# Key and query normalisation by a full matmul of means, with both V projections ahead of the first scores

### What is the reference?

```python
def _ln(v, w, b):
    mu = jnp.mean(v, axis=-1, keepdims=True)
    var = jnp.mean(jnp.square(v - mu), axis=-1, keepdims=True)
    return (v - mu) * jax.lax.rsqrt(var + LN_EPS) * w + b
k = (x @ Wk.T).reshape(b, t, h, s)      # h = 16 heads, s = 16
q = (x @ Wq.T).reshape(b, t, h, s)
v = (x @ Wv.T).reshape(b, t, h, s)
k = _ln(k, kln_w, kln_b)
q = _ln(q, qln_w, qln_b)
dot = jnp.einsum('bqhs,bkhs->bhqk', q, k) * scalefactor
...                                      # causal mask, softmax, times v, projection, residual, LayerNorm
```

### Which lines change?

The constants `head_rows` and `head_back` give way to one 128 x 128 matrix, `head_mean`, that holds 1/16 where two channels share a head. One matmul of it per channel chunk writes each channel's head variance straight to that channel, so ln and exp now run over 128 x 576 instead of 128 x 72, and `back` is gone. The result of exp lands in the tile of the keys or queries, and DVE multiplies it by the raw projection, which stays in PSUM; the copy out of PSUM is gone. The orders of the lists change: on the tensor engine the pieces run K0, Q0, K1, Q1 and then both V halves, and then the first scores. Variances run between whole projections. All four key slots of half 0 and the query scaling of half 0 go to DVE; of half 1 two key slots stay on DVE, and two slots and the query scaling go to POOL.

```diff
@@ -80,10 +80,7 @@
     put("center", np.eye(P, dtype=np.float32) - same_head / HD)
     put("ident", np.eye(P, dtype=np.float32))
 
-    row = np.arange(32)
-    put("head_rows", np.concatenate([(row[None, :] % (HPC * EC) == c * HPC + p[:, None] // HD) / HD
-                                     for c in range(EC)], axis=1))
-    put("head_back", np.concatenate([p[:, None] % 32 == c * HPC + p[None, :] // HD for c in range(EC)], axis=1))
+    put("head_mean", same_head / HD)
     put("all_mean", np.full((P, P), 1.0 / E, np.float32))
     put("ones", np.ones((P, P), np.float32))
     put("same_half", (p[:, None] // NX == p[None, :] // NX).astype(np.float32))
...
@@ -179,8 +176,6 @@
         sq = part(tmp, 0, EC, NT)
         sd = part(tmp, EC * NT, EC, NT)
         rs = part(tmp, 2 * EC * NT, EC, NT)
-        hsd = part(tmp, 2 * EC * NT, 4, QT // 2)
-        hrs = part(tmp, 2 * EC * NT + 2 * QT, 4, QT // 2)
         scal = sb("scal", [P, 2, KM])
         xr = sb("xr", [P, 2, EC, TRI * SEQ])
         ssb = part(tmp, 0, 2, HEADS, SEQ)
...
@@ -482,14 +474,12 @@
 
         @block.tensor
         def _(pe):
-            def proj(w, x, half, bank, between=None):
+            def proj(w, x, half, bank):
 
                 for c in range(EC):
                     for k in range(EC):
                         ins = pe.matmul(ps[:, bank + c, 0:HALF], w[:, k, c * P:(c + 1) * P], x[:, k, hs_(half)],
                                         start=(k == 0), stop=(k == EC - 1))
-                    if c == 0 and between:
-                        between()
                 return ins
 
 
...
@@ -532,53 +522,37 @@
                 x = layer_in(layer)
                 w = wa0 if layer == 0 else wa1
 
-                def head_variance(x_, squares, count, buf, half, bank, done):
-
-                    pe.wait_ge(squares, count)
-                    if x_:
-                        pe.wait_ge(s_raw_kept, x_)
-                    for t in range(4):
-                        at = half * HALF + t * QT // 2
-                        for c in range(EC):
-                            ins = pe.matmul(ps[32 * t:32 * t + 32, bank, HALF:HALF + QT // 2],
-                                            C("head_rows")[:, 32 * c:32 * c + 32], buf[:, c, at:at + QT // 2],
-                                            start=(c == 0), stop=(c == EC - 1))
+                def head_variance(squares, half, buf, bank, done):
+
+                    pe.wait_ge(squares, half + 1)
+                    for c in range(EC):
+                        ins = pe.matmul(ps[:, bank + c, 0:HALF], C("head_mean"), buf[:, c, hs_(half)], start=True, stop=True)
                     ins.then_inc(done, 1)
-
-                def back(x_, bank):
-
-                    pe.wait_ge(s_hrs_ready, x_ + 1)
-                    for t in (0, 2, 1, 3):
-                        if t == 1:
-                            pe.wait_ge(s_back_first, 2 * x_ + 2)
-                        for c in range(EC):
-                            at = c * QT + t % 2 * QT // 2
-                            ins = pe.matmul(ps[:, bank + t // 2, at:at + QT // 2],
-                                            C("head_back")[32 * t:32 * t + 32, c * P:(c + 1) * P],
-                                            hrs[32 * t:32 * t + 32, x_], start=True, stop=True)
-                        ins.then_inc(s_back_psum if t % 2 else s_back_first, 1)
 
                 if layer == 0:
                     wk_, wq_, wv_ = wkc[:, 0], wkc[:, 1], w[:, 2]
                     pe.wait_ge(s_w_ready, 2)
                     pe.wait_ge(s_h0_ready, 2)
                     proj(wk_, x, 0, 0).then_inc(s_kraw, 1)
+                    proj(wq_, x, 0, 4).then_inc(s_qraw, 1)
+                    pe.wait_ge(s_ld_cst, 16)
+                    head_variance(s_sq_k, 0, sq, 6, s_kvar)
                     pe.wait_ge(s_h0_ready, 4)
-                    pe.wait_ge(s_ld_cst, 16)
-                    proj(wk_, x, 1, 2, lambda: head_variance(0, s_sq_k, 1, sq, 0, 6, s_kvar)).then_inc(s_kraw, 1)
-                    back(0, 6)
-                    proj(wq_, x, 0, 4, lambda: head_variance(1, s_sq_k, 2, sq, 1, 0, s_kvar)).then_inc(s_qraw, 1)
+                    proj(wk_, x, 1, 2).then_inc(s_kraw, 1)
                     pe.wait_ge(s_khat_ready, 1)
-                    back(1, 0)
+                    head_variance(s_sq_q, 0, sd, 0, s_qvar)
+                    pe.wait_ge(s_hsd_ready, 1)
+                    proj(wq_, x, 1, 6).then_inc(s_qraw, 1)
+                    pe.wait_ge(s_hsd_ready, 2)
+                    head_variance(s_sq_k, 1, sq, 0, s_kvar)
                     pe.wait_ge(s_ld_a0v, 16)
-                    proj(wv_, x, 0, 6, lambda: head_variance(2, s_sq_q, 1, sd, 0, 2, s_qvar)).then_inc(s_vt_psum, 1)
-                    pe.wait_ge(s_khat_ready, 2)
-                    back(2, 2)
+                    pe.wait_ge(s_qhat_ready, 1)
+                    proj(wv_, x, 0, 4).then_inc(s_vt_psum, 1)
+                    pe.wait_ge(s_hsd_ready, 3)
+                    head_variance(s_sq_q, 1, sd, 0, s_qvar)
                     pe.wait_ge(s_vt_ready, 1)
-                    proj(wq_, x, 1, 6).then_inc(s_qraw, 1)
-                    pe.wait_ge(s_qhat_ready, 1)
-                    proj(wv_, x, 1, 2, lambda: head_variance(3, s_sq_q, 2, sd, 1, 4, s_qvar)).then_inc(s_vt_psum, 1)
-                    back(3, 4)
+                    proj(wv_, x, 1, 4).then_inc(s_vt_psum, 1)
+                    pe.wait_ge(s_hsd_ready, 4)
                 else:
                     wq_, wk_, wv_ = w[:, 0], w[:, 1], w[:, 2]
                     pe.wait_ge(s_ld_a1, 16)
...
@@ -594,7 +568,7 @@
 
                 def scores(n, i):
                     if i == 1:
-                        pe.wait_ge(s_vt_ready if layer == 0 else s_qb_ready, 2 + 2 * layer)
+                        pe.wait_ge(s_khat_ready if layer == 0 else s_qb_ready, 2 + 2 * layer)
                     if i == PAIRS // 2 - 1:
                         pe.wait_ge(s_q_ready, 2 * layer + 2)
                     if i == PAIRS // 2:
...
@@ -936,12 +910,8 @@
                 def spread_keys(half, first, last):
 
                     for h in range(first, last):
-                        if layer == 0:
-                            ins = act.activation(kb[:, :, h, hs_(half)], kc[:, :, hs_(half)], ACT.Identity,
-                                                 bias=scal[:, 1, h:h + 1], scale=scal[:, 0, h:h + 1])
-                        else:
-                            ins = act.activation(kb[:, :, h, hs_(half)], kc[:, :, hs_(half)], ACT.Copy,
-                                                 scale=C("head_of")[:, h:h + 1])
+                        ins = act.activation(kb[:, :, h, hs_(half)], kc[:, :, hs_(half)], ACT.Copy,
+                                             scale=C("head_of")[:, h:h + 1])
                     return ins
 
                 def keep_values_t(half, bank):
...
@@ -954,39 +924,26 @@
                         act.wait_ge(raw, half + 1)
                         act.activation(buf[:, :, hs_(half)], ps[:, bank:bank + 2, 0:HALF], ACT.Square).then_inc(done, 1)
 
-                    def head_deviation(x_, psum, half, bank):
+                    def head_deviation(x_, psum, half, bank, buf):
+
                         act.wait_ge(psum, half + 1)
-                        act.activation(hsd[:, x_], ps[:, bank, HALF:HALF + QT // 2], ACT.Ln, bias=C("eps"))\
+                        act.activation(buf[:, :, hs_(half)], ps[:, bank:bank + 2, 0:HALF], ACT.Ln, bias=C("eps"))\
                            .then_inc(s_hsd_ready, 1)
                         act.wait_ge(s_hsd_ready, x_ + 1)
-                        act.activation(hrs[:, x_], hsd[:, x_], ACT.Exp, scale=-0.5).then_inc(s_hrs_ready, 1)
-
-                    def scale_queries(half):
-                        act.wait_ge(s_qhat_ready, half + 1)
-                        act.activation(qt[:, :, hs_(half)], cx[:, :, hs_(half)], ACT.Identity, bias=par_col("qln_b"),
-                                       scale=par_col("qln_w")).then_inc(s_q_ready, 1)
-
-                    act.wait_ge(s_ld_par, 16)
+                        act.activation(buf[:, :, hs_(half)], buf[:, :, hs_(half)], ACT.Exp, scale=-0.5)\
+                           .then_inc(s_hrs_ready, 1)
+
                     act.wait_ge(s_ld_cst, 16)
                     head_square(sq, s_kraw, 0, 0, s_sq_k)
-                    head_deviation(0, s_kvar, 0, 6)
+                    head_square(sd, s_qraw, 0, 4, s_sq_q)
+                    head_deviation(0, s_kvar, 0, 6, kc)
                     head_square(sq, s_kraw, 1, 2, s_sq_k)
-                    act.wait_ge(s_scal_ready, 1)
-                    act.wait_ge(s_khat_ready, 1)
-                    spread_keys(0, 2, 3)
-                    head_deviation(1, s_kvar, 1, 0)
-                    head_square(sd, s_qraw, 0, 4, s_sq_q)
-                    spread_keys(0, 3, 4).then_inc(s_kb_ready, 1)
-                    head_deviation(2, s_qvar, 0, 2)
-                    keep_values_t(0, 6)
```

(65 more changed lines are left out.)

### Where does the old version spend its time?

How to read it: one execution, slowest core, us unless ns; L and a number is a source line. 1 busy time by engine, 2 the same in 40 slices (tenths; PEclk the granted TensorE clock), 3 DMA queues, 4 the chain that set the end, 5 groups by cost and what they waited for, 6 DMA issues and landing times.

```text
span 361.2 us, 6631 instructions
## 1 busy us (share of the span) xinstructions
PE 321.5 (89%) x2561; PEld 270.1 (75%) x2561; DVE 218.1 (60%) x441; ACT 181.6 (50%) x359; POOL 140.1 (39%) x170
## 2 busy tenths in 40 slices
PE   4989979878988797898779999999999899999991
PEld 3866657655554475676479999989999799899971
DVE  0024489641345578654347997866268889974515
ACT  1114566535444485554446666555554556556611
POOL 0000124100000017621257899878866456554400
PEclk9999989999899999579989999999999999999997
DMA  7999900030000000000000000000399993000002
GB/s 250 437 458 405 412 24 3 3 116 2 0 0 0 2 0 2 1 2 3 3 0 0 3 0 2 0 3 2 83 230 225 228 230 72 0 2 3 0 2 65
DMA packets 8606, 29.52 MB, mean 82 GB/s; under 512 B 1600, under 2 KB 2816, under 8 KB 8192
## 3 DMA queue, kind: packets, MB, share of 16 engines
q1 hardware_dynamic: 8576, 29.10, 25.7%
HBM read 28.36 MB, written 0.74 MB: 81 GB/s over the span
## 4 chain that ended last, share of the span: by engine, by line
PE 61%; DVE 18%; DMA 7%; issue 5%; ACT 5%; SPq 1%; POOL 0%; DVEq 0%; ACTq 0%
PE ps L856 19%; PE ps L876 9%; DMA tmp<-fs_dram 5%; PE ps L501 4%; PE ps L489 4%; PE ps L734 3%; DVE into L1638 2%; PE ps L667 2%; PE ps L638 2%; PE ps L519 2%; PE ps L609 2%; DVE h_parts L1622 2%; PE ps L659 2%; PE ps L742 2%; PE ps L556 2%
## 5 line engine op out<-in xcount | busy, mean ns | idle before, releaser
L856 PE MATMUL ps<-parts 128*128 128x288 f32 x768 | 106.4, 299 | 4.6 <-POOL parts L1239 2.2
L856 PEld LDWEIGHTS ps<-parts 128*128 128x128 f32 x768 | 103.9, 190 | 6.2 <-ACT parts L933 4.2
L1233 POOL TENSOR_TENSOR parts<-into,parts 128x256 fp32r<-128x256 f32 x64 | 50.7, 809 | 27.7 <-ACT parts L933 27.4
L876 PE MATMUL ps<-h_parts,parts 128*128 128x288 f32 x384 | 52.9, 297 | 1.2 <-DVE h_parts L1622 0.6
L876 PEld LDWEIGHTS ps<-h_parts,parts 128*128 128x128 f32 x384 | 51.3, 188 | 3.2 <-issue 2.4
L1207 POOL TENSOR_TENSOR xr<-ha,cst 128x216 f32<-128x216 f32 x16 | 9.5, 613 | 81.0 <-ACT ha L949 65.4
L1233 POOL TENSOR_TENSOR parts<-wdown,parts 128x256 fp32r<-128x256 f32 x32 | 28.3, 885 | 24.8 <-ACT parts L933 24.8
L1168 ACT ACTIVATE qt<-ps,bup 128x576 f32<-128x576 f32 x32 | 23.8, 742 | 23.5 <-PE ps L856 23.4
L1622 DVE TENSOR_TENSOR h_parts<-into,h_parts 128x576 fp32r<-128x576 f32 x32 | 28.6, 900 | 11.3 <-ACT h_parts L1153 11.3
L1256 POOL TENSOR_TENSOR into<-qt,hb 128x576 f32<-128x576 f32 x22 | 31.8, 1446 | 7.2 <-ACT hb L1171 7.2
L933 ACT ACTIVATE parts<-into 128x256 fp32r<-128x256 f32 x64 | 26.0, 410 | 6.4 <-PE ps L856 6.4
(11 more groups left out here) (222 smaller groups left out, 517.3 us busy)
## 6 DMA issues: line engine op xcount, KB each, us to landing
tmp<-fs_dram SPq DMA_DIRECT2D x18, 288.0 KB, 11.5
wdown<-wdown_in SPq DMA_DIRECT2D x1, 4096.0 KB, 36.4
big<-patches_in SPq DMA_DIRECT2D x3, 576.0 KB, 8.0
cx<-fs_dram SPq DMA_DIRECT2D x6, 288.0 KB, 10.2
xc<-fs_dram SPq DMA_DIRECT2D x4, 288.0 KB, 11.0
psb<-fs_dram SPq DMA_DIRECT2D x4, 288.0 KB, 12.3
into<-wa_in SPq DMA_DIRECT2D x2, 512.0 KB, 7.8
into<-wa_in SPq DMA_DIRECT2D x1, 1024.0 KB, 4.8
```

The lines of the kernel that those rows point to most:

```text
L856: ins = pe.matmul(ps[:, 4 + 2 * (u % 2) + half, 0:HALF], w_parts[:, u % WS, w_part, k * P:(k + 1) * P], x_part[:, k, hs_(half)], start=(k ...
L876: ins = pe.matmul(ps[:, 2 * half + c, 0:HALF], w_parts[:, (WU + p) % WS, w_part, c * P:(c + 1) * P], h_parts[:, p % HS, h_part, hs_(half)] ...
L1233: pool.tensor_tensor(w_parts[:, u % WS, 1], w_, w_parts[:, u % WS, 0].bitcast(F32), ALU.subtract)\
```

### How fast was the old version?

| | us |
|---|---|
| time, median of 3 runs | 363.18 (361.84 to 363.2) |
| the profiled execution, its own time | 363.47 |
| its span in the trace | 361.2 |
| PE busy | 321.5 (89%) |
| PEld busy | 270.1 (75%) |
| DVE busy | 218.1 (60%) |
| ACT busy | 181.6 (50%) |
| POOL busy | 140.1 (39%) |

### What happened to the run time?

Change in run time: -1.1%.

| | before | after |
|---|---|---|
| median time | 362.93 us (360.82 to 363.2, 7 runs) | 358.6 us (356.13 to 360.13, 7 runs) |
| ratio after to before | | 0.9892, 95% interval 0.9856 to 0.9929 |
| profiled execution: time, span | 363.47, 361.2 us | 360.13, 358.3 us |
| PE busy, DVE busy, ACT busy, POOL busy | 321.5, 218.1, 181.6, 140.1 us | 318.1, 216.9, 180.3, 142.6 us |

The kernel became faster by 1.1%. That ratio is one of means and makes some 3.9 us; the medians differ by 4.3.

What follows compares the result with a forecast made beforehand. The tensor engine was taken as the bound up to the first scores: 7.1 us of matmuls leave, 4.8 us are added, net -2.3 us from 362.93 us. The forecast was 360.9 us, range 359.4 to 362.9.

Steps and rivals of the forecast that it cites:

- variances, and the spread back over the channels: Tensor engine before first scores: small variances and `back` leave, 7.1 us; new variance matmuls add 4.8 us; net -2.3 us.
- the tensor engine bounds the stretch: From 22.8 to 43.3 us the tensor engine is busy 19.94 of 20.50 us, so work leaving its list shortens the path.
- the six projections stay: Tensor engine before the first scores: the six projections remain, with no change in time counted.
- The price of the new variance: Two 128x128 by 288 matmuls, four times, at a LayerNorm mean's 1.19 us: 4.8 us added on the tensor engine.
- ln, exp and the product hide behind a projection: After each variance, ACT and DVE's 2.1 us run during a projection about as long; a few tenths' stall possible at K0.
- the rest only starts earlier: Behind the first scores softmax keeps DVE's pace and everything after starts earlier; nothing counted for the clock.
- The way to a slower kernel: Four waits of about 1 us, POOL's 5 us slowing DVE: some 4 us lost, 364.9 us; chance of slower 0.09.
- POOL's three operations: POOL's new work at 1.7 us each, ending near 45 us, before the fourth pair's scores need it.

### Why the kernel gained 3.9 us where 2.3 were predicted

The prediction was 360.9 us with a range of 359.4 to 362.9; the median is 358.6. Direction and mechanism were right. The size was not: 2.3 us is six tenths of the gain.

The main cause: in front of the first scores the tensor engine's list of work sets the pace, and the change shortened it from 20.46 to 16.46 us. The ledger, by starts of successive groups in the two timelines (K and Q are keys and queries, 0 and 1 the two halves of the tokens):

| on the tensor engine, first projection to first scores | before | after | predicted | measured |
|---|---|---|---|---|
| variances, and the spread back over the channels | 1.63 + 5.52 us | 3.99 us | -2.3 | -3.16 |
| six projections | 13.31 us | 12.00 us | 0 | -1.31 |
| wait for DVE's product at K0 | 0 | 0.47 us | a few tenths | +0.47 |
| sum | 20.46 us | 16.46 us | -2.3 | -4.00 |

**That the tensor engine bounds the stretch** held. With the old spread matmuls put back as dead work into the changed kernel, the time from the first projection to the first scores grew by 6.08 us. With DVE's four copies out of PSUM put back it was 0.07 us shorter: DVE waits for ACT anyway, 2.82 us in front of K0's product. Before the change the list was not far ahead of the others: at the fourth variance its matmuls ended at 40.35 us and ACT's square, which that variance needs, at 40.36. Whether a shorter list in the old order would have waited there no run tells.

**That the six projections stay**, that is cost what they did before, is the step that failed. They kept their shape, but before the change each run was cut by groups of 32-column or 32-row matmuls. Behind such a group a half projection took 1.17 us instead of 0.97, because its first weight load did not run ahead. Seven half projections stood behind one, six of them timed singly, so 7 x 0.20 = 1.4 us, an estimate near the 1.31 of the ledger. Nine matmuls of 32 columns put between the chunks of the changed kernel cost 3.92 us, nine of 128 columns in the same places 1.98; behind the first a half projection took 1.17 us, behind the second 1.02. So most of the 0.20 us goes with the change of shape, and 0.05 with any short matmul in between. The rows for it were in the profile before: weight loads that start together with their matmul, and "0.39 issue" on the load engine in front of the small group. The Trainium skill, TensorEngine Tiling (Array Packing), section Key Properties, says that "Mode switching requires drain"; the longer group behind a change of shape fits this, though the traces show the time and not a drain. The Trainium skill, TensorE: Matmul & The Clock Gate, section Step-by-step: what each phase is for, says that loads are pulled ahead of matmuls in flight when they go to the background weight buffer; with one shape throughout the loads here start 0.24 us before their matmuls, which fits, though no run shows which buffer they go to.

**The price of the new variance** was the second miss, too high by 0.8 us in all. It was taken as 1.19 us from a LayerNorm mean whose weight load had to wait for DVE. Inside a full list the same matmuls take 0.97 us, and 1.08 at the one place behind a wait; four took 3.99 us, not 4.8. The better row was in the profile before, directly in front of that mean in the chain of waits: the LayerNorm's variance, of the same shape (L527), took 0.97 us. That row, and the wait of the mean's weight load in the timeline:

```profile
76.71 0.97 PE ps L527 x4
...
77.62 0.78 PEld L519 LDWEIGHTS ps<-res,cst 128*128 128x128 f32 x4 [0.40 <-DVE res L1418]
```

**That ln, exp and the product hide behind a projection** held except at K0, where they take 2.3 us against 2.1 of projection and the engine waits 0.47 us; a stall of a few tenths had been expected there.

**That the rest only starts earlier** held through both layers: from the first projection to the first softmax step the changed kernel needed 4.11 us less (21.36 to 17.25), to the first output projection 4.17 less (46.37 to 42.20), and to the last one, in layer 1, 4.2 less (151.9 to 147.7). Behind that the profiled execution, the slowest of its seven, lost 1.5 us in the expert stage (187.9 against 186.4 us behind the last output projection). The granted clock goes with that: at one place there the tensor engine waits for DVE, 1.70 us before and 1.85 after, and over the 3.8 us behind the wait the clock stayed at 1.00 before but averaged 0.55 after, near its lower level of 1.2 GHz. First the kernel before, then the changed one:

```profile
284.20:288.00 3.80, 3.80 (x28) 3.72 (x29) 3.25 (x5) 1.37 (x3) 0.90 (x2) 1.00 1.05 226
279.86:283.66 3.80, 3.80 (x17) 3.80 (x18) 2.53 (x4) 0.60 (x2) 0.14 (x2) 0.55 1.05 226
```

The changed kernel with DVE's copies put back needed 186.5 us for the same stage, so nothing ties the loss to the change. The ratio, 3.9 us with an interval of 2.6 to 5.2, is what 4.2 carried to the end would give.

**The way to a slower kernel**, a wait of about 1 us at each of the four pieces while POOL's work slows DVE, did not come: the waits add up to 0.47 us, POOL's three operations took 2.4 us together instead of the 5 counted, and from the first softmax step to the first output projection the kernel took 24.9 us, as before (25.0).

### What carries over to other kernels?

When the tensor engine's list bounds a stretch, count changes of the stationary shape as well as matmuls: here each group of 32-column or 32-row matmuls among 128 x 128 ones cost its own time and 0.2 us of the group behind it, and two full matmuls that do redundant work (0.97 us) were cheaper than two small groups (0.41 and 1.37 us). Price a matmul by a row of the same surroundings: behind a wait 1.19 us, in a full list 0.97. Work taken off an engine that waits anyway (DVE's copies here) paid nothing.

### What was not expected of the hardware?

A 128-partition matmul of 32 stationary columns and 72 moving ones took 0.24 us between 128 x 128 work and lengthened the next chunk from 0.97 to 1.17 us; the same with 128 columns took 0.17 us and lengthened it to 1.02. Behind waits of much the same length in the expert stage (1.70 and 1.85 us) the granted clock stayed at 1.00 in one execution and averaged 0.55 over the next 3.8 us in another. POOL's multiply and add over 128x576 took 0.81 us here, while its plain multiply over the same size in layer 1 took 1.71 us; no run tells why. The start of the first projection varied from 21.61 to 22.90 us over six traces, before anything that the edits touch, which is why the stretch is read from that point and not from the span's start.
